# Expert weights turned by VectorE and their products interleaved with the projections, in a transformer layer with repeated attention

## The diff under test

- VectorE turns w1 in SBUF with its transpose, which works in 32x32 blocks: 64 transposes, each 128 partitions by 256 columns, that read every eighth column of w1 and write `w1T`. The TensorE transposes and ScalarE's copies of them are gone. w1 arrives in four DMAs of 32 partitions for each expert, w2 with its rows ordered to match.
- The expert products gather in two PSUM banks over all eight experts; two copies (one for each half) replace the eight additions to w12.
- Expert 0 is multiplied after the weight turns of the projections. Of experts 1 to 7 a quarter is multiplied after each of the next 28 projection jobs, and VectorE turns a quarter of experts 2 to 7 after each of 24. The last eight jobs are followed by three row scores each.
- The ring of banks for projection jobs has two banks instead of six. `xs` and `rs` have SBUF of their own.
- The first stack is loaded once the parts of batch 0 are written, the second after the next part of batch 1.
- GpSimd adds the output bias to h in eight pieces, in steps 1 to 8, instead of once. The weight loads of experts 4 to 7 no longer stand behind that addition and behind the writes of all parts. The memset of the third stack's ones comes between the two splits of step 0's maxima.

```diff
-def plan_experts():
...
+MUL_LEAD = 5
+NAT_FROM, NAT_PER = 24, 3
+
+
+def front_mul(k):
+
+    p = k - MUL_LEAD
+    return divmod(4 + p, 4) if 0 <= p < 4 * (NEXP - 1) else None
+
+
+def front_turn(k):
+
+    p = k - MUL_LEAD
+    return (2 + p // 4, p % 4) if 0 <= p < 4 * (NEXP - 2) else None
+
+
+def front_nat(k):
+
+    p = k - MUL_LEAD - NAT_FROM
+    return range(NAT_PER * p, NAT_PER * (p + 1)) if p >= 0 else ()
+
+
+FRONT_JOBS = MUL_LEAD + 32
+FRONT_NATS = NAT_PER * (FRONT_JOBS - MUL_LEAD - NAT_FROM)
+FRONT_MAX = FRONT_NATS + 5
...
-        W_BANK, W_RING = (PV_BANK, 2), 2
...
-        w1b = work[:, 0:4096].rearrange("p (u k n) -> p u k n", u=2, k=2)
+        w1b = work[:, 0:4096].rearrange("p (u k n) -> p u k n", u=2, k=8)
...
-        xs = qst[:, 0, 0:3072].bitcast(F32).rearrange("p (r n) -> p r n", r=3)
-        rs = qst[:, 1, 0:3072].bitcast(F32).rearrange("p (r n) -> p r n", r=3)
+        xs = sb("xs", [P, 3, 512], F32)
+        rs = sb("rs", [P, 3, 512], F32)
...
-        RING = 6
+        RING = 2
+        W_BANK = (PV_BANK, 2)
...
+        def load_first(eng, e, landed):
+
+            for i in range(4):
+                eng.dma_start(w1b[32 * i:32 * i + 32, e % 2],
+                              w1[e].rearrange("(b h) n -> h b n", h=32)[:, :, 256 * i:256 * i + 256]).then_inc(landed, 16)
+
+        def load_second(eng, e, landed):
+
+            eng.dma_start(w2b[:, e % 2], w2[e].rearrange("(p k) m -> p k m", k=8)).then_inc(landed, 16)
 
...
-            for n in range(4):
+            def parts_out(n):
...
-            for r in range(4):
-                sp.wait_ge(part_out[r], 16 * 8)
-                sp.wait_ge(vt_out[r], 16 * 4)
+
+            def parts_landed(b):
+                for r in range(4):
+                    sp.wait_ge(part_out[r], 16 * 4 * (b + 1))
+                    sp.wait_ge(vt_out[r], 16 * 2 * (b + 1))
...
+            parts_out(0)
+            parts_out(1)
+            parts_landed(0)
             load(Step(0, 0))
+            parts_out(2)
             load(Step(0, 1))
+            parts_out(3)
+            parts_landed(1)
             max_to_stack(Step(0, 0), 0)
...
             def load_w1(e):
-                if e >= 4:
-                    pool.wait_ge(w_turned, 4 * (e - 1))
-                pool.dma_start(w1b[:, e % 2], w1[e].rearrange("(k p) n -> p k n", p=P)).then_inc(w1_loaded[e % 2], 16)
+                pool.wait_ge(w_turned, 4 * (e - 1))
+                load_first(pool, e, w1_loaded[e % 2])
 
             def load_w2(e):
-                if e >= 4:
-                    pool.wait_ge(w_mul, e - 1)
-                pool.dma_start(w2b[:, e % 2], w2[e].rearrange("(k p) n -> p k n", p=P)).then_inc(w2_loaded[e % 2], 16)
-
-            pool.wait_ge(w_mul, 2)
-            for e in range(2, 4):
-                load_w1(e)
-                load_w2(e)
+                pool.wait_ge(w_mul, e - 1)
+                load_second(pool, e, w2_loaded[e % 2])
+
+            load_w1(2)
+            load_w2(2)
+            load_w1(3)
             pool.wait_ge(consts, 5)
             for u in range(2):
                 pool.memset(kst[KS:KM, u, :], 1.0).then_inc(ones_set, 1)
                 pool.wait_ge(ones_set, u + 1)
-
-            pool.wait_ge(hn_ready, 4)
-            pool.wait_ge(in_b, 16 * 2)
-            pool.tensor_tensor(h[:], h[:], bias_o[:].unsqueeze(1).broadcast_to([P, NT, D]),
-                               ALU.add).then_inc(h_biased, 1)
-            pool.wait_ge(h_biased, 1)
-            for r in range(4):
-                pool.wait_ge(part_out[r], 16 * 8)
-            pool.memset(kst[KS:KM, 2, :], 1.0).then_inc(ones_set, 1)
-            pool.wait_ge(ones_set, 3)
-            load_w1(4)
-            for e in range(5, NEXP):
+            for e in range(4, NEXP):
                 load_w1(e)
                 load_w2(e - 1)
             load_w2(NEXP - 1)
+
+            def bias_h(k):
+
+                if k == 0:
+                    pool.wait_ge(hn_ready, 4)
+                    pool.wait_ge(in_b, 16 * 2)
+                pool.tensor_tensor(h[:, 2 * k:2 * k + 2, :], h[:, 2 * k:2 * k + 2, :],
+                                   bias_o[:].unsqueeze(1).broadcast_to([P, 2, D]), ALU.add).then_inc(h_biased, 1)
 
             def split_max(s, T):
 
...
             split_max(Step(0, 0), 0)
+            pool.wait_ge(max_split, 4)
+            for r in range(4):
+                pool.wait_ge(part_out[r], 16 * 8)
+            pool.memset(kst[KS:KM, 2, :], 1.0).then_inc(ones_set, 1)
+            pool.wait_ge(ones_set, 3)
             split_max(Step(0, 0), 1)
-            over_steps(step)
+            for n in range(STEPS):
+                step(Step(0, n), has_ctx=n > 0, has_split=0 < n <= STEPS - BG, has_next=n < STEPS - 1)
+                if 1 <= n <= NT // 2:
+                    bias_h(n - 1)
...
         @block.scalar
         def _(act):
 
 
-            for e in range(2):
-                act.dma_start(w1b[:, e], w1[e].rearrange("(k p) n -> p k n", p=P)).then_inc(w_first[e], 16)
-                act.wait_ge(in_w, 16 * 10)
-                act.dma_start(w2b[:, e], w2[e].rearrange("(k p) n -> p k n", p=P)).then_inc(w_second[e], 16)
-
-            def w_copies(e, r):
-                for k in range(4):
-                    act.wait_ge(w_turned, 4 * e + k + 1)
-                    act.copy(w1T[:, r, 2 * k:2 * k + 2, :].rearrange("p a n -> p (a n)"),
-                             ps[:, (4 * e + k) % W_RING, :]).then_inc(w_evac, 1)
+            load_first(act, 0, w_first[0])
+            act.wait_ge(in_w, 16 * 10)
+            load_second(act, 0, w_second[0])
+            load_first(act, 1, w_first[1])
+            load_second(act, 1, w_second[1])
 
             def make_mid(x_n):
                 act.wait_ge(x_rest, x_n + 1)
...
-                w_copies(e, e % 2)
-
             def tail_roots(n, count):
 
...
-            def w_add(e, r, first=False):
-                dve.wait_ge(w_mul, e + 1)
-                if not first:
-                    dve.wait_ge(w_acc, e)
-                dve.tensor_tensor(w12[:], w12[:], ps[:, W_BANK[r], :].rearrange("p (m n) -> p m n", m=2), ALU.add).then_inc(w_acc, 1)
-
+            def turn_w(e, part):
+
+                r = e % 2
+                if part == 0:
+                    if e < 2:
+                        dve.wait_ge(w_first[e], 64)
+                    else:
+                        dve.wait_ge(w1_loaded[r], 64 * (e // 2))
+                        dve.wait_ge(w_mul, e - 1)
+                flat = w1b[:, r].rearrange("p b n -> p (b n)")
+                for k in range(2 * part, 2 * part + 2):
+                    last = dve.transpose(w1T[:, r, k, :], flat[:, k::8])
+                last.then_inc(w_turned, 1)
...
+            def first_rows(units):
+                for c in units:
+                    row_max(Step(0, 0), c)
+                    if c in (NAT_HALF - 1, NN - 1):
+                        finish_max(Step(0, 0), c // (NN - 1))
+
+            for part in range(4):
+                turn_w(0, part)
             x_n = 0
...
                 if kind == "turn" and a == 0:
-                    w_add(0, 0, first=True)
-                    w_add(1, 1)
+                    for part in range(4):
+                        turn_w(1, part)
...
+                if front_turn(k):
+                    turn_w(*front_turn(k))
+                first_rows(front_nat(k))
+            dve.wait_ge(w_mul, NEXP)
+            for m in range(2):
+                dve.tensor_copy(w12[:, m, :], ps[:, W_BANK[m], 0:D]).then_inc(w_acc, 1)
+            first_rows(range(FRONT_NATS, NN))
...
-            for what, at, *part in [u for u in EXPERT_PLAN if u[0] != "max"]:
-                if what == "nat":
-                    row_max(Step(0, 0), at)
-                    if at in (NAT_HALF - 1, NN - 1):
-                        finish_max(Step(0, 0), at // (NN - 1))
-                if what == "mul" and part[0] == 3:
-                    w_add(at, at % 2)
...
             pe.transpose(misc[:, NT:NT + 4], bias_p[:], identf[0:4, 0:4]).then_inc(rows_turned, 1)
-            def turn_w(e, part):
+            def mul_w(e, part):
 
                 r = e % 2
                 if part == 0:
-                    if e < 2:
-                        pe.wait_ge(w_first[r], 16)
-                    else:
-                        pe.wait_ge(w1_loaded[r], 16 * (e // 2))
-                if 4 * e + part >= W_RING:
-                    pe.wait_ge(w_evac, 4 * e + part - W_RING + 1)
-                for k in range(2 * part, 2 * part + 2):
-                    for kc in range(2):
-                        at = 256 * (k % 2) + P * kc
-                        last = pe.transpose(ps[:, (4 * e + part) % W_RING, at:at + P],
-                                            w1b[:, r, kc, P * k:P * (k + 1)], identf[:])
-                last.then_inc(w_turned, 1)
-
-            def mul_w(e, part):
-
-                r, m, half = e % 2, part // 2, part % 2
-                if part == 0:
```

(190 more changed lines are left out.)

## The program it belongs to

```python
h = W[x]                                        # x (2, 1024) ids, W (50257, 256)
n = layernorm(h)
q, k, v = split(n @ Wqkv.T + bqkv)              # 16 heads of 16
ctx = self_attention(q, k, v, causal)           # softmax(q k^T / 4 + mask) v
for _ in range(2):
    ctx = self_attention(ctx, k, v, causal)
h = h + ctx @ out_w.T + out_b
mid = einsum('amh,ehn->aemn', layernorm(h), w1) # w1 (8, 256, 1024), no activation between
h = h + einsum('aemn,enh->amh', mid, w2)        # w2 (8, 1024, 256)
```

## Where the time went without the edit

| | before |
|---|---|
| time, median of 3 runs | 897.83 us (897.49 to 899.68) |
| profiled execution: its time, its span | 894.88 us, 893.1 us |
| TensorE busy (PE) | 832.3 us, 93% of the span |
| VectorE busy (DVE) | 717.1 us, 80% |
| ScalarE busy (ACT) | 566.8 us, 63% |
| GpSimd busy (POOL) | 248.5 us, 28% |
| granted TensorE clock, mean | 0.977 |

### Profiler output for the unedited kernel

One profiled execution on the slowest core, in us unless ns is written; L12 is line 12 of the kernel. 1 busy time (PEld: TensorE's weight loads), 2 busy tenths in 40 slices (PEclk: granted clock), 3 DMA queues, 4 the chain that ended last, 5 costly groups with the idle time before them and its releaser, 6 DMA issues.

```text
span 893.1 us, 17209 instructions
## 1 busy us (share of the span) xinstructions
PE 832.3 (93%) x6146; PEld 434.4 (49%) x6146; DVE 717.1 (80%) x1335; ACT 566.8 (63%) x1152; POOL 248.5 (28%) x460
## 2 busy tenths in 40 slices
PE   3986876999999999999999999999999999999978
PEld 2753565754444444444444444444444444444446
DVE  1289303568999999999999999999999998899346
ACT  3154521147787777877777777787777777677731
POOL 6324210011333332333323233332331222312110
PEclk8899998999999999999999999999999999999989
DMA  8285899424675556765576655667545674450012
GB/s 276 92 279 132 228 194 215 151 30 69 96 114 86 84 85 91 112 90 84 86 100 99 96 84 85 97 96 106 83 82 83 99 104 69 80 83 3 14 36 82
DMA packets 54332, 93.22 MB, mean 104 GB/s; under 512 B 13268, under 2 KB 39144, under 8 KB 51944
## 3 DMA queue, kind: packets, MB, share of 16 engines
q1 hardware_dynamic: 47592, 73.26, 48.9%
q0 software_dynamic: 4032, 14.68, 6.0%
q10 hardware_dynamic: 2624, 4.19, 1.4%
HBM read 70.53 MB, written 18.87 MB: 100 GB/s over the span
## 4 chain that ended last, share of the span: by engine, by line
PE 83%; DMA 5%; ACT 4%; DVE 4%; issue 2%; SPq 1%; POOL 0%; ACTq 0%; DVEq 0%; POOLq 0%
PE ps L1043 23%; PE ps L1028 22%; PE ps L1012 21%; PE ps L950 6%; PE ps L1015 5%; PE ps L1079 3%; DMA work<-in_L_ffn_w 2%; DMA qst<-mrow 1%; PE ps L935 1%; DVE qst L751 1%; ACT work L671 1%; ACT qst L622 1%; DVE hn L728 1%; PE ps L1052 1%; PE ps L992 1%
## 5 line engine op out<-in xcount | busy, mean ns | idle before, releaser
L803 DVE TENSOR_REDUCE mx<-ps 128x1 f32<-128x512 f32 (+3 forms) x912 | 536.3, 650 | 49.1 <-PE ps L1015 29.7
L671 ACT ACTIVATE work<-ps 128x512 f32<-128x512 f32 (+1 forms) x960 | 478.2, 556 | 150.1 <-PE ps L1028 133.1
L1012 PE MATMUL ps<-kst,qst 96*128 96x512 bf16 (+3 forms) x1152 | 320.0, 327 | 0.0
L1028 PE MATMUL ps<-qst,kst 99*128 99x512 bf16 (+3 forms) x1152 | 305.7, 327 | 6.5 <-DMA qst<-mrow 3.1
L1043 PE MATMUL ps<-work,vst 128*32 128x512 f32 (+3 forms) x2304 | 220.8, 493 | 0.7 <-POOL work L568 0.7
L568 POOL TENSOR_SCALAR_AFFINE_SELECT work<-work 128x512 f32<-128x512 f32 x192 | 124.2, 647 | 247.1 <-ACT work L671 245.1
L1028 PEld LDWEIGHTS ps<-qst,kst 99*128 99x128 bf16 x1152 | 99.6, 97 | 131.6 <-ACT work L671 51.8
L1012 PEld LDWEIGHTS ps<-kst,qst 96*128 96x128 bf16 x1152 | 112.5, 98 | 90.1 <-DVE mx L803 38.6
L1015 PE MATMUL ps<-mask_r,mask_l 128*128 128x128 bf16 x768 | 147.0, 220 | 0.0
L1043 PEld LDWEIGHTS ps<-work,vst 128*32 128x32 f32 x2304 | 57.6, 109 | 103.9 <-ACT work L671 48.8
L1015 PEld LDWEIGHTS ps<-mask_r,mask_l 128*128 128x128 bf16 x768 | 75.5, 98 | 31.2 <-issue 0.3
(11 more groups left out here) (88 smaller groups left out, 464.0 us busy)
## 6 DMA issues: line engine op xcount, KB each, us to landing
qst<-q_parts SPq DMA_DIRECT2D x144, 128.0 KB, 6.7
kst<-k_parts SPq DMA_DIRECT2D x144, 128.0 KB, 7.1
work<-in_L_ffn_w POOLq DMA_DIRECT2D x12, 1024.0 KB, 12.3
vst<-v_ones SPq DMA_DIRECT2D x24, 512.0 KB, 10.9
q_parts<-qT SPq DMA_DIRECT2D x64, 96.0 KB, 2.0
work<-in_L_ffn_w ACTq DMA_DIRECT2D x4, 1024.0 KB, 8.6
v_ones<-vt SPq DMA_DIRECT2D x16, 256.0 KB, 3.7
q_parts<-qst SPq DMA_DIRECT2D x16, 192.0 KB, 2.8
```

Of the source, the lines that this page charges most:

```text
L671: act.activation(dst, src, ACT.Exp).then_inc(key_used, 1)
L803: dve.tensor_reduce(mx[:, heads[0]:heads[-1] + 1, i, half], src, AX.X, ALU.max).then_inc(nat_used, 1)
L1012: last = pe.matmul(o, qst[0:KS, s.u, q0:q0 + P], kst[0:KS, s.u, S * a + k0:S * a + k0 + w], start=True, stop=not diag)
L1028: last = pe.matmul(ps[:, ST_BANK + unit % ST_RING, x_h * w:(x_h + 1) * w], kst[0:KM, s.u, S * a + P * j:S * a + P * (j + 1)], qst[0:KM, s. ...
```

## A guess before measuring

Attention was taken as bounded by TensorE, the stage before it (22 to 190 us) by phases waiting on each other, no engine full. Attention opening 33 us earlier, plus 2 us for the addition: 897.8 - 33 + 2 = 867 us, range 853 to 884.

## Measured

Change in run time: -4.1%.

| | before | after |
|---|---|---|
| time, median | 897.72 us (897.49 to 899.68, 4 runs) | 861.64 us (858.89 to 861.83, 4 runs) |
| ratio after / before | | 0.9586 (0.9563 to 0.961) |
| profiled execution: its time, its span | 894.88, 893.1 us | 858.89, 856.8 us |

The change is 36.1 us faster. The profiled execution after is the lowest of its four runs, 2.8 us under the median, so its spans are read against other profiles with some 3 us to spare. First the head of the page after: span, and busy time of each engine.

A forecast was written before the change was run, and what follows sets the result against it.

The forecast's parts named there:

- Attention unchanged: From 190 us on, TensorE is busy 688.3 of 703.1 us; the change leaves that work alone but for the bias on h.
- The 21.9 us of TensorE transposes counted as saved time: Before attention, from 22 us: removing 128 expert-weight transposes cuts TensorE from 137.2 to 115.3 us, so attention could open at 137 us.
- GpSimd's addition counted only as a cost: The 9.2 us bias addition on h goes into eight attention steps and delays them by 2 us.
- 20 us of gaps: Before attention: two-bank ring, norms made in order by VectorE and weight landings leave 20 us, so attention opens near 157 us.
- VectorE's transposes, 23 to 46 us: Before attention: VectorE gains 64 transposes of 256 columns, each half to all of a 512-column one's 0.717 us.
- VectorE's sum for the stage, 104 to 127 us: From 22 us to attention: VectorE's busy time rises from 81.3 us to 104 to 127 us, close behind TensorE, not over it.
- The rival, each of six experts waiting out 27.9 us: Before attention: weight landings total 167 us, attention opens at 217 us, end at 925 us; chance of slower by over 0.3%: 0.05.

## Review

### Why the prediction was right, and which of its terms were not

The prediction was 867 us, 853 to 884; measured were 861.64 us. Direction, place and size were right, the account behind them only in part, and that the sum came out so near is in part luck.

**The main cause.** The kernel is faster because attention opens 38 us earlier, at 151.9 us in place of 190.1 us of the profiled executions, and it opens earlier because TensorE's waits ahead of it were filled or taken away. Step by step from the kernel before: GpSimd's part of the change alone (bias in eight pieces within attention, expert 4's load no longer behind the addition) took it from 898.38 to 882.47 us, 15.9 us; mixing and the early load of the first stack, with TensorE still turning the weights, on to 863.11 us, another 19.4 us; VectorE turning the weights, which the change leads with, the last 1.5 us, which the intervals do not tell from nothing. The shares hold for this order of adding the parts. The middle step also holds the two-bank ring, the sums kept in PSUM, the new tiles and the new time of two GpSimd memsets, which were not tried one by one. The parts need each other: with the mixing undone the changed kernel took 877.92 us (16.3 us lost; in part perhaps because a write of q then stood behind the first stack's loads, and VectorE, through ScalarE, 12.7 us for it), with the first stack loaded late 883.39 us (21.8 us lost).

**Attention unchanged: right.** From its opening it takes 704.9 us against 703.0 us. The prediction counted 2 us for GpSimd's addition inside attention, and 1.9 us came, but not from there: with the addition in eight pieces alone the same stretch took 703.1 us. What the 1.9 us are stays open.

**The 21.9 us of TensorE transposes counted as saved time: the step that failed.** The prediction took TensorE's busy time less the transposes, 115.3 us, as what the stage needs. TensorE's work did come down to 118.3 us. But with the transposes put back on TensorE, still mixed and with the old layout of the loads, the kernel took 863.11 us, 1.5 us more, and TensorE was busy 826.0 us instead of 814.8 us: the transposes were worth 11 us of its time. Mixed, TensorE then ran without a gap from 36 to 104 us; relieved of the transposes it got ahead of the weights, and stood 3.1 us between 50 and 60 us for the load of an expert's w2, which GpSimd had issued behind four loads of the next expert's w1, 8 us after its buffer was free. With the loads of experts 2 to 7 taken out (the output then lacks their products), VectorE turning took 846.65 us and TensorE turning 858.53 us: 11.9 us of saving, of which 1.5 us are left with the loads.

**GpSimd's addition counted only as a cost: the term that was missed.** The prediction took its 9.2 us as a small delay moved into attention. It had been a price in the projections: a VectorE subtraction of 0.68 us ran 9.05 us beside it, TensorE stood up to 8.2 us behind that, and the load of expert 4 stood behind it, behind the writes of all parts and behind a memset. The Trainium skill, page "SBUF — State Buffer", section "SBUF: two separate sides", says that VectorE and GpSimd share one pair of ports, which one of them holds for a whole instruction, and that a VectorE operation with two SBUF inputs is then held off by a GpSimd operation that reads SBUF. This case's trace agrees: the 9.05 us subtraction has two SBUF inputs, and it ended at 86.10 us, the addition at 85.56 us. With the addition in pieces within attention no such subtraction took over 0.69 us.

**20 us of gaps: too many.** From 22 us to the opening, TensorE is idle 129.9 - 118.3 = 11.6 us. The sum came out near because its errors offset each other. The prediction took 21.9 us from the transposes, some 11 us from the gaps (30.8 us of idle TensorE down to 20) and 2 us off for the addition; in the order of the steps above the runs gave 1.5 us for the turning, 19.4 us for mixing with the early stack, and 15.9 us gained for the addition and its loads.

**VectorE's transposes, 23 to 46 us: right,** 35.6 us. They stayed under TensorE, as was said. VectorE's sum for the stage, 104 to 127 us, was too high: it was busy 88.5 us of it, among other things because the long subtraction (8.3 us) was gone, the normalising took 6.5 us less, and the eight additions to w12 (5.5 us) had become two copies.

**The rival, each of six experts waiting out 27.9 us: wrong.** The slowest landing was 14.4 us, the median 7.3 us, and TensorE's waits for weights after 22 us came to 4.6 us.

### What to carry to other kernels

When work is taken off the busiest engine of a stage, ask what it waits for next: here it was the load of the next weights, so that 11 us less of TensorE gave 1.5 us, and only a run without the loads showed the saving. Look then at the queue that the load stands in: here w2 of one expert was issued behind w1 of the next, 8 us after its buffer was free. A long instruction of GpSimd beside VectorE is to be priced by what VectorE does meanwhile: look for a group whose longest instruction is far above its median, as 9.05 us against 0.69 us. Before mixing two stages, see that what the second one needs, here the first stack, is written and loaded early enough: mixed but with the first stack late the kernel took 883.39 us, unmixed with the stack early 877.92 us.

### What the runs showed of the hardware

- VectorE's transpose of 128x256 float32 from SBUF, every eighth column read, took 610 ns, 2.4 ns per column; that of 128x512 from PSUM, read in order, took 711 ns, 1.4 ns per column. The source does not make the difference: 128x512 from SBUF, read in order, took 702 ns (after). What is left is the stride, or a cost of each instruction that weighs more on 256 columns; that was not tried.

```profile
L853 DVE STREAM_TRANSPOSE cT<-ps 128x512 f32<-128x512 f32 x48 | 34.1, 711 | 18.5 <-PE ps L1004 18.5
L886 DVE STREAM_TRANSPOSE ctxT<-cn 128x512 f32<-128x512 f32 x8 | 5.6, 702 | 0.0
```

- Four normalising operations of VectorE took 7.98 us where they ran beside two GpSimd memsets that only write (44.25 to 51.38 us, before), and 1.38 us elsewhere. After the change the memsets fall at 32.9 to 39.9 us, beside a VectorE that waits, transposes or takes statistics, and all 16 of these operations take 5.6 us in place of 12.1 us. TensorE had waited 2.6 us for the normalised rows before (L987 for L728), and no longer does.

```profile
43.87 7.98 DVE L728 TENSOR_SCALAR hn<-h,mv,rstd 128x256 f32<-128x256 f32 x4
```
```profile
44.25 7.13 POOL L525 MEMSET kst<- 3x4096 bf16 x2
```
